# A three-stage feed-forward and attention kernel: the down projection is spread over two slices, and scaling, halves and additions change engines

## What was changed

In the fused stage the down projection of a group's chunk moves from the first slice of the next group to its second and third, two of its four parts in each. ScalarE copies each part out of PSUM times 0.5, and GpSimd adds the residual to the whole chunk. GpSimd also scales the normalised rows and makes the tokens' low half, both of which VectorE did; routing moves two slices behind. Tokens are loaded into four buffers, and the zero fill of the scatter's target is issued from the start of the stage, two parts per group, not one per group and the rest after it.

In the shared stages the down projection is split over the first two slices, and the turning of the next chunk comes a slice earlier. ScalarE scales the scatter's rows, 128 tokens at a time, spread over the slices of the first 14 chunks at most, and GpSimd only issues the sends. LATE goes from 11 to 12, so one chunk moves from f2s to f2t.

```diff
-LATE = 11
+LATE = 12
...
+        RING = 4
...
+        DOWN_AT = {1: (0, 1), 2: (2, 3)}
+        DOWN_BANK = [0, 1, 1, 0]
...
+                def body(i):
+                    for m in range(KI):
+                        at = at_slot(i, m + 2)
+                        if at:
+                            pass_on(*at)
+                        if fill:
+                            for n in range(m * PER_GROUP // KI, (m + 1) * PER_GROUP // KI):
+                                clear(PER_GROUP * i[0] + n)
+                    if not first(i):
+                        store(group(i, -1))
+                        if exists(i, 1):
+                            load_added(i[0] + 1, 1 - i[1])
...
                 if fill:
-                    for i in range(lead, s.PARTS):
-                        clear(i)
+                    for n in range(PER_GROUP * lead, s.PARTS):
+                        clear(n)
                     _, tail, zeros, filled = fill
                     tail = tail.rearrange("(p r) d -> p r d", p=P)
                     sp.dma_start(tail, zeros[:].unsqueeze(1).broadcast_to([P, tail.shape[1], D])).then_inc(filled, 16)
+                each_group(sp, body)
+                store(END)
...
+                def scale(i, k):
+                    u, n, un = seq(i, k), side(i, k), side(i, k, RING)
+                    pool.wait_ge(vare_ok, u + 1)
+                    pool.tensor_tensor(rstd[n][:], vare[n][:], neg_half[:], ALU.pow).then_inc(rstd_ok, 1)
+                    pool.wait_ge(rstd_ok, u + 1)
+                    if positive(uses(i, k)):
+                        pool.wait_ge(xn_out[n], 16 * uses(i, k))
+                        pool.wait_ge(t_ok, u - 1)
+                    hold(pool, pool_passed)
+                    for j in range(J):
+                        last = pool.tensor_scalar(xn[n][:, j, :], x[un][:, j, :], mv[n][:, j, 0:1], rstd[n][:, j:j + 1],
+                                                  ALU.subtract, ALU.mult)
+                    last.then_inc(xn_ok, 1)
...
                     pool.tensor_scalar(xT_hi[v][:], xT[side(i, 1)][:], 1.0, 0.0, ALU.mult, ALU.add).then_inc(hi_ok, 1)
...
+                    pool.wait_ge(hi_ok, c + 1)
+                    pool.tensor_tensor(xT_lo[v][:], xT[side(i, 1)][:], xT_hi[v][:].bitcast(F32), ALU.subtract).then_inc(lo_ok, 1)
...
+                def add(i):
+                    c, u, w = i
+                    pool.wait_ge(xa_in[u], 16 * w + 16)
+                    pool.wait_ge(half_ok, J * c + J)
+                    pool.tensor_tensor(y[u][:], y[u][:], xa[u][:], ALU.add).then_inc(y_ok, 1)
+
+                def body(i):
                     for m in range(KI):
                         if m == 2 and exists(i, 1):
-                            high(i, i + 1, 1 - v)
-                        at = normed_at(i, m)
+                            halves(i, i[0] + 1, 1 - i[1])
+                        if m == 3 and not first(i):
+                            add(group(i, -1))
+                        at = at_slot(i, m + 2)
                         if at:
-                            root(*at)
+                            scale(*at)
...
+                def half(i, j):
+                    c, u, w = i
+                    act.wait_ge(o_ps, J * c + j + 1)
+                    if j == 0 and positive(w):
+                        act.wait_ge(y_out[u], 16 * w)
+                    act.mul(y[u][:, j, :], psO[DOWN_BANK[j]][:, 0:D], 0.5).then_inc(half_ok, 1)
...
                         act.copy(h_hi[v][:, m, :], h[m % 2][:]).then_inc(hhi_ok, 1)
-                        at = turned_at(i, m)
-                        if at:
-                            copy_turned(*at)
-
-                copy_turned(-1, 1)
+                        if not first(i):
+                            for j in DOWN_AT.get(m, ()):
+                                half(group(i, -1), j)
+                        if exists(i, m):
+                            copy_turned(i, m)
...
                         dve.tensor_tensor(h[m % 2][:], act_g[m % 2][:], psU[m % 2][:], ALU.mult).then_inc(h_ok, 1)
-                        dve.wait_ge(hhi_ok, KI * i + m + 1)
+                        at = at_slot(i, m - 2)
+                        if at:
+                            route(*at)
+                        dve.wait_ge(hhi_ok, KI * c + m + 1)
                         dve.tensor_tensor(h_lo[v][:, m, :], h[m % 2][:], h_hi[v][:, m, :].bitcast(F32),
                                           ALU.subtract).then_inc(hlo_ok, 1)
-                        if m == 0 and positive(i):
-                            for j in range(J):
-                                add(i - 1, j, 1 - v, w if v else w - 1)
-                        if m == 2 and exists(i, 1):
-                            low(i, i + 1, 1 - v)
-                        for at, task in ((scaled_at(i, m), scale), (routed_at(i, m), route), (normed_at(i, m), norm)):
-                            if at:
-                                task(*at)
+                        at = at_slot(i, m + 2)
+                        if at:
+                            norm(*at)
...
+                def down(i, j):
+                    c, u, _ = i
                     pe.wait_ge(hlo_ok, KI * c + KI)
...
+                    bank = DOWN_BANK[j]
+                    bank_free(bank)
...
+                    former[bank] = (half_ok, J * c + j + 1)
...
-                        if m == 0 and positive(i):
-                            down(i - 1, 1 - v, former)
-                            former = {0: (y_ok, J * i - 1), 1: (y_ok, J * i)}
-                        at = routed_at(i, m)
+                        if not first(i):
+                            for j in DOWN_AT.get(m, ()):
+                                down(group(i, -1), j)
+                        if exists(i, m):
+                            turn(i, m)
+                        at = at_slot(i, m - 1)
                         if at:
-                            logits(*at, former[lg_bank(*at)])
-                            former[lg_bank(*at)] = routed(*at)
-                        at = turned_at(i, m)
-                        if at:
-                            turn(*at)
-                    return former
-
...
+        DOWN_AT = {0: (0, 1), 1: (2, 3)}
+        SENDING = min(count - 1, 14)
...
+        def rows_at(slot):
+
+            def until(n):
+                return min(s.NTL, (n * s.NTL + KI * SENDING - 1) // (KI * SENDING))
+
+            return range(until(slot), until(slot + 1))
...
-                return min(GROUPS, 2 + n * GROUPS // count)
+                return min(GROUPS, 2 + n * GROUPS // SENDING)
...
-                def scale_rows(g):
-                    u, i = g % 2, g // 2
-                    pool.wait_ge(source_in[u], 16 * i + 16)
-                    if i:
-                        pool.wait_ge(sent[u], 16 * GT * i)
-                    pool.tensor_tensor(scaled[u][:], source[u][:],
-                                       scatter[1][:, g * GT:(g + 1) * GT].unsqueeze(2).broadcast_to([P, GT, D]),
-                                       ALU.mult).then_inc(scaled_ok, 1)
-
-                def send(g):
-                    pool.wait_ge(scaled_ok, g + 1)
-                    for j in range(GT):
-                        pool.indirect_dma_start(
-                            out=scatter[0], out_offset=bass.IndirectOffsetOnAxis(ap=place[:, g * GT + j:g * GT + j + 1], axis=0),
-                            in_=scaled[g % 2][:, j, :], in_offset=None).then_inc(sent[g % 2], 16)
+                def send(t):
+                    pool.wait_ge(scaled_ok, t + 1)
+                    u = t // GT % 2
+                    pool.indirect_dma_start(
+                        out=scatter[0], out_offset=bass.IndirectOffsetOnAxis(ap=place[:, t:t + 1], axis=0),
+                        in_=scaled[u][:, t % GT, :], in_offset=None).then_inc(sent[u], 16)
...
-                    scale_rows(0)
                     pool.wait_ge(scatter[2], 16 * s.PARTS + 16)
-                    for g in range(GROUPS):
-                        if g + 1 < GROUPS:
-                            scale_rows(g + 1)
-                        send(g)
+                    for t in range(s.NTL):
+                        send(t)
...
+                def scale_row(t):
+                    u, i = t // GT % 2, t // GT // 2
+                    if t % GT == 0:
+                        act.wait_ge(source_in[u], 16 * i + 16)
+                        if i:
+                            act.wait_ge(sent[u], 16 * GT * i)
+                    act.mul(scaled[u][:, t % GT, :], source[u][:, t % GT, :], scatter[1][:, t:t + 1]).then_inc(scaled_ok, 1)
...
-                        if m == KI - 2 and not is_last(c):
+                        if m == 1 and not is_last(c):
                             hi_of(c + 1, 1 - u)
+                        if scatter:
+                            for t in rows_at(KI * c + m):
+                                scale_row(t)
...
```

(141 more changed lines are left out.)

205 lines of the change are left out of this document (68 added, 137 removed).

## What the kernel has to compute

```python
def _layernorm(x, axis=-1, eps=1e-05):
    m = jnp.mean(x, axis=axis, keepdims=True)
    v = jnp.var(x, axis=axis, keepdims=True)
    return (x - m) / jnp.sqrt(v + eps)
...
        def _swiglu(x, gw, uw, dw):
            return jax.nn.silu(x @ gw) * (x @ uw) @ dw
        b, s, h = hidden_states.shape
        x = hidden_states.reshape(-1, h)
        shared_out = _swiglu(x, shared_gate_w, shared_up_w, shared_down_w)
        logits = x @ gate_w
        topk_ids = jnp.argmax(logits, axis=-1)
        topk_val = jnp.max(logits, axis=-1)
        scores = jax.nn.sigmoid(topk_val)[:, None]
        xs = x * scores
...
        sorted_x = xs[order]
        g = _grouped_mm(sorted_x, routed_gate_w, tokens_per_expert)
        u = _grouped_mm(sorted_x, routed_up_w, tokens_per_expert)
        d = _grouped_mm(jax.nn.silu(g) * u, routed_down_w, tokens_per_expert)
        inv = jnp.argsort(order)
        routed_out = d[inv]
        return (shared_out + routed_out).reshape(b, s, h)
...
    x = x + 0.5 * _L0_ffn_ref(_layernorm(x, axis=-1), ...)
    x = x + _L0_attn_ref(_layernorm(x, axis=-1), ...)
    x = x + 0.5 * _L0_ffn_ref(_layernorm(x, axis=-1), ...)
```

## Where the time went without the edit

| | before |
|---|---|
| time, median of 3 (lowest to highest) | 5043.78 us (5031.85 to 5053.57) |
| profiled execution, its span | 5041.98 us, 5040.4 us |
| TensorE busy | 4479.6 us (89%) |
| VectorE, ScalarE, GpSimd busy | 2873.8, 1956.7, 2270.9 us |
| mean DMA rate over the span | 145 GB/s |

### Profiler output for the unedited kernel

One profiled execution on the slowest core, in us unless ns is written; L12 is line 12 of the kernel. 1 busy time (PEld: TensorE's weight loads), 2 busy tenths in 40 slices (PEclk: granted clock), 3 DMA queues, 4 the chain that ended last, 5 costly groups with the idle time before them and its releaser, 6 DMA issues. The chain is left out here.

```text
span 5040.4 us, 100176 instructions
## 1 busy us (share of the span) xinstructions
PE 4479.6 (89%) x27996; PEld 3593.7 (71%) x27997; DVE 2873.8 (57%) x8507; ACT 1956.7 (39%) x3968; POOL 2270.9 (45%) x2189
## 2 busy tenths in 40 slices
PE   7838997999996899999999999988859779999988
PEld 6737886888885566666666666657747668888877
DVE  7754443333333777777777777767765423333345
ACT  2202232333332455555555555552212223333322
POOL 1104433455554454554554554531116654555355
PEclk9969999999998999999999999998979989999999
DMA  5555444333332555455454554534526433333276
GB/s 188 180 179 171 149 155 133 116 124 121 127 128 71 160 149 150 145 148 150 145 145 144 148 150 139 154 102 149 155 87 200 163 125 125 129 116 128 88 228 221
DMA packets 532109, 729.10 MB, mean 145 GB/s; under 512 B 43633, under 2 KB 391281, under 8 KB 531825
## 3 DMA queue, kind: packets, MB, share of 16 engines
q1 hardware_dynamic: 479600, 558.30, 36.4%
q0 software_dynamic: 52224, 167.82, 10.2%
HBM read 431.29 MB, written 292.55 MB: 144 GB/s over the span
## 5 line engine op out<-in xcount | busy, mean ns | idle before, releaser
L1949 DVE CUSTOM_DVE_ANT_0 at_masked<-at_psS,at_beyond 128x256 f32<-128x256 f32 (+1 forms) x2048 | 909.9, 485 | 328.9 <-PE at_psS L2070 305.4
L1830 ACT ACTIVATE at_probT<-at_psT 128x384 f32<-128x384 f32 x1024 | 453.9, 491 | 267.9 <-PE at_psT L2088 234.9
L2070 PE MATMUL at_psS<-at_k_st,at_q_st 96*128 96x256 f32 (+1 forms) x2048 | 485.9, 320 | 7.3 <-DMA at_q_st<-stack_d 4.4
L1827 ACT ACTIVATE at_probT<-at_psT 128x512 f32<-128x512 f32 x512 | 305.9, 598 | 459.9 <-PE at_psT L2085 459.9
L1757 POOL TENSOR_SCALAR_AFFINE_SELECT at_probT<-at_probT 128x512 f32<-128x512 f32 x384 | 246.3, 641 | 472.1 <-ACT at_probT L1830 370.8
L2070 PEld LDWEIGHTS at_psS<-at_k_st,at_q_st 96*128 96x128 f32 x2048 | 393.0, 196 | 44.8 <-DVE at_nmax L1949 11.3
L2088 PE MATMUL at_psT<-at_q_st,at_k_st 98*128 98x384 f32 x1024 | 392.4, 384 | 30.5 <-ACT at_probT L1830 29.6
L2100 PE MATMUL at_psC<-at_probT,at_v_col 128*32 128x256 f32 (+1 forms) x4096 | 388.6, 451 | 4.5 <-POOL at_probT L1757 0.6
L1761 POOL TENSOR_SCALAR_AFFINE_SELECT at_probT<-at_probT 128x512 f32<-128x512 f32 x384 | 243.9, 635 | 243.4 <-ACT at_probT L1827 243.4
L2088 PEld LDWEIGHTS at_psT<-at_q_st,at_k_st 98*128 98x128 f32 x1024 | 204.4, 200 | 108.1 <-ACT at_probT L1830 97.9
L2085 PE MATMUL at_psT<-at_q_st,at_k_st 98*128 98x512 f32 x512 | 245.7, 481 | 21.2 <-DMA at_q_st<-at_mT_lo 20.2
(11 more groups left out here) (427 smaller groups left out, 13736.5 us busy)
## 6 DMA issues: line engine op xcount, KB each, us to landing
stack_d<-at_pr_hi SPq DMA_DIRECT2D x128, 512.0 KB, 2.8
at_k_st<-stack_d SPq DMA_DIRECT2D x128, 384.0 KB, 4.2
at_q_st<-stack_d SPq DMA_DIRECT2D x256, 192.0 KB, 4.9
stack_d<-at_pr_lo SPq DMA_DIRECT2D x128, 256.0 KB, 3.1
grouped_d<-zeros SPq DMA_DIRECT2D x20, 1024.0 KB, 9.8
f2e_x<-grouped_d SPq DMA_DIRECT2D x148, 128.0 KB, 2.1
routed_d<-f2e_o SPq DMA_DIRECT2D x148, 128.0 KB, 1.7
f1e_x<-grouped_d SPq DMA_DIRECT2D x144, 128.0 KB, 2.1
```

The source lines that it names most:

```text
L1827: act.activation(probT[t][:, 2 * i:2 * i + 2, 0:2 * P], bank[:].rearrange("p (h q) -> p h q", h=2), ACT.Exp).then_inc(ex_ok, 1)
L1830: act.activation(probT[t][:, i, :], bank[:, 0:3 * P], ACT.Exp).then_inc(ex_ok, 1)
L1949: last = dve.tensor_tensor_reduce(masked[(S_AT[t] + i) % S_BANKS][:, n * 2 * P:n * 2 * P + w].rearrange("p (a c) -> p a c", c=P), psS[(S_A ...
L2070: last = pe.matmul(psS[(S_AT[t] + i) % S_BANKS][:, n * 2 * P:n * 2 * P + w], q_st[g][0:ROWS, head, t * P:(t + 1) * P], k_st[g][0:ROWS, hea ...
```

## Timing with the edit

Run time went down by 3.1%.

The changed kernel takes 4880.91 us (median of four runs, 4877.91 to 4892.77); the kernel before took 5041.42 us beside it (5031.85 to 5053.57). The ratio is 0.9685, with a 95% interval of 0.9658 to 0.9712: about 160 us less, where 90 us less was forecast. The profiled execution spans 4878.0 us, with TensorE busy for 4442.2 us (91%), VectorE 2716.9, ScalarE 2084.5 and GpSimd 2548.3 us.

What follows compares the result with a forecast made beforehand. TensorE was taken to set the pace in all the stages touched, so only its idle time could be won. The terms summed to -106 us, less 16 for new waits: -90, giving 4955 us, range 4905 to 5010.

Steps and rivals of the forecast that it cites:

- an allowance for new waits: Whole sum: 16 us taken off the gain, as the fused stage leaves VectorE with long chains in each slice.
- 30 us on the second fused stage: Second fused stage: TensorE's 32.5 us of waits for VectorE's residual add and low half should mostly go, -30 us.
- GpSimd has room: Second fused stage: GpSimd, busy 30.59 of 220 us, can take over work from VectorE; no separate size given.
- The first fused stage was put at 22 us: First fused stage: -22 us, with the zero fill now competing for DMA.
- the zero fill as a burden: First fused stage: the zero fill now competes for DMA; counted within that stage's -22 us.
- The first shared stage was put at 14 us: First shared stage: 17 of 340 us idle; earlier transposes and split projections should win 14 us.
- 22 of tail: End of second shared stage: with rows scaled on ScalarE, 128 sends take about 163 us, ending before TensorE: -22 us.
- 19 of the moved chunk: Second shared stage: one chunk fewer there saves 19 us, from 104 matmuls at 1841 per 340 us.
- 9 of waits: Second shared stage: one chunk fewer also saves 9 us of waits.
- 10 us more for its added chunk: Last stage: one more chunk costs 20 us, less 10 of the 18.3 us waited for the tokens' low half.
- The prediction's way to a slower kernel: Shared and fused stages: GpSimd contention and ScalarE delays cost 1 to 2 us per chunk or group; about 5085 us; slower 0.05.

## Afterwards

### Why the time fell further than predicted

No single part makes the 160 us. In the profiled executions, 162 us apart, the two fused stages became 40.9 and 25.9 us shorter and the first two shared stages 32.5 and 62.3 us: TensorE waits less in them, and the gaps behind the first fused and the second shared stage have mostly closed. Undone one at a time in the changed kernel, the largest parts are: rows of the scatter scaled by ScalarE and not by GpSimd, 49 us, of which 45 lie in the second shared stage; the down projection of the fused stage a slice later and in halves, 36 us; the new matmul order in the shared stages, 28 us; the earlier zero fill, 20 us. Against them, GpSimd's scaling in the fused stage costs 14 us. These figures overlap, and are not a sum. The four token buffers, the tokens' low half and the addition on GpSimd, the later routing and the chunk moved to the last stage were not undone by themselves.

The forecast was 90 us less, and 70 us more came. Of these, 19 lie in the first fused stage, 18 in the first shared stage, 12 in the second and 3 in the last, and 16 are an allowance for new waits that did not come; attention, which the forecast left out, adds 10, and the second fused stage and the routed stages came out 4 and 3 us worse than forecast. The steps behind these terms, and those that erred the other way, are:

- The prediction put 30 us on the second fused stage, as TensorE waited 32.5 of 220 us for VectorE's addition of the residual and its low half of the hidden rows. It measured 25.9 us (304.8 to 278.9). Both waits are gone. With the down projection alone put back behind the first slice, the stage was 20.2 us longer.
- The step that failed in this stage is "GpSimd has room". It rested on 30.59 busy us of 220, and put no price on the new work: one scaling of 128 by 256 takes it 1260 ns, and VectorE 413. GpSimd became busy for 207.68 of 220 us, and TensorE waits 11.7 us there for its rows. With this scaling alone put back on VectorE, the stage was 7.7 us shorter still and the whole kernel took 4866.7 us. This error went the other way from those below, and so made the miss smaller.
- The first fused stage was put at 22 us, with the zero fill as a burden. It measured 40.9 us (333.0 to 292.1). The step that failed is the zero fill of the scatter's target, which the sum had as a cost alone: before, SyncE spent 30.97 us on issuing twelve parts of it behind the last store, and the stage's barrier waited for it, 36 us without a matmul. That gap was in the trace, and the sum has no term for it. With the fill alone put back, the gap was 38.6 us in place of 7.0, the matmuls took 11.7 us less, and the kernel took 4900.8 us. The burden is real, and smaller than the relief. Without the early fill the rest of the change took 21.2 us off this stage.
- The first shared stage was put at 14 us and measured 32.5 us (471.1 to 438.6). The direction was right, and the step that failed is the size of this term: 17 idle us of 340 are about 24 over the stage, and the prediction took a little over half of that, and took the busy time as fixed. TensorE's waits fell from 31 to 10 us, what is left being three single waits at the stage's start and end, and the same 2496 matmuls took 427.5 us of busy time in place of 439.6. At most some 5 of these 12 us can be put to the clock (an estimate): before, it was 0.50 for some 10 us of the stage, behind waits of 2.1 to 2.2 us for the low half of the hidden rows, and with the change it was 1.00 but for the stage's start and end. The other 7 come back with the old order of the matmuls alone, at the same clock as with the new one (434.6 us busy); why the matmuls take less in the new order is not shown. The order alone is enough for the whole gain: with GpSimd scaling the rows again, the stage stayed at 437.4 us.
- The second shared stage was put at 50 us less (22 of tail, 19 of the moved chunk, 9 of waits) and measured 62.3 us (292.8 to 230.5). The mechanism was right: the sends end before the last matmul, though first scaling to last send takes 197.3 us where 163 were forecast. The tail, TensorE's wait for the next stage's first load, went from 31.6 to 6.5 us, and between the first and the last matmul TensorE's busy time fell by 24.8 us (19 forecast for the chunk) and its idle time by 12.6 (9 forecast), so each term was somewhat too small. With GpSimd scaling the rows again, GpSimd's chain from first scaling to last send took 266 to 268 us under two pacings of its loads, and the stage 275 to 276 us in both, though the matmuls took 245.5 us in one and 231.6 in the other: there the chain sets the stage's length. So 45 us hang on the engine that scales. The other 18 us came even with GpSimd scaling: its chain was 284.6 us long before, with 21.0 us of waits for the rows' loads within the stage, and 2.5 us of such waits with the moved chunk and the new order. What each of these two is worth was not measured.
- The last stage was put at 10 us more for its added chunk and measured 6.7 us (231.3 to 238.0). TensorE's wait for the tokens' low half fell from 18.3 to 2.5 us, more than the 10 us that were counted; its wait for the low half of the hidden rows, which was not in the sum, rose from 4.1 to 12.2 us.
- The 16 us taken off for new waits, as the fused stages would leave VectorE with long chains, did not come: in 220 us of the second fused stage TensorE waited 0.2 us for VectorE. The wait that is left there is for GpSimd, and its cost is inside the stage's figure above.
- The prediction's way to a slower kernel, in which ScalarE's scaling of rows holds up the activations, did not occur: in the first shared stage TensorE waited for nothing between start and end, with 128 scalings of 503 ns on ScalarE.

Of the profiled executions' difference of 162 us, 10 lie in attention, whose code is the same and which took anything from 1784 to 1797 us in these kernels. The three kernels in which GpSimd scales the scatter's rows have the longest (1790.0 to 1796.9 us), the five in which ScalarE does 1783.7 to 1787.9. With one profiled execution of each that is a hint; whether the change has a part in these 10 us stays open.

### What to carry to other kernels

Ahead of giving an engine more work, price that work on that engine: an idle share tells how much room there is, not how much is needed. Look at the gaps between stages as well as at the stages: a queue of DMA issues at a stage's end holds the barrier though no engine computes, and can be moved to where others run. Where an operation that blocks for long stands beside a tight chain, either moving it to another engine or giving the chain a slice of slack took the wait away here, and the second took away another wait too.

### What the hardware showed

GpSimd scaled 128 by 256 elements with two operands per partition in 1260 ns, though 128 by 1024 with constants took it 1046 ns. The Trainium skill ("GPSIMD Engine Reference", 4.1 Engine selection) has operations with one input at roughly line rate there; the form with constants, about 1 ns for each of 1024 elements of a partition, agrees; that with operands per partition, about 5 ns for each of 256, does not, and the measurement decides.

A subtraction of VectorE that begins while GpSimd works can last until GpSimd is done. In the first shared stage of the kernel before, the 96 low halves of the hidden rows have a median of 693 ns and a longest of 3895 ns. Timeline around one of the long ones:

```profile
481.35 3.90 DVE L992 TENSOR_TENSOR f1s_h_lo<-f1s_h,f1s_h_hi 128x512 fp32r<-128x512 f32 x1 [0.69 <-ACT f1s_h_hi L943]
...
481.10 3.60 POOL L878 TENSOR_TENSOR f1s_scaled<-f1s_source,f_score 128x2048 f32<-128x2048 f32 x1 [22.31 <-DMA f1s_source<-xn_d]
...
485.30 0.39 PE L1034 MATMUL f1s_psO<-f_sw_hi,f1s_h_hi 128*128 128x256 f32 x1 [2.15 <-DVE f1s_h_lo L992]
```

It starts 0.25 us behind GpSimd's scaling, ends 0.55 us after it, and TensorE waits 2.15 us for it. The Trainium skill ("SBUF — State Buffer", SBUF: two separate sides) calls the port pair of the two engines an exclusive lock and not a split of bandwidth; this row agrees. With the new order of matmuls and GpSimd's scaling, the longest low half in that stage was still 3871 ns, and TensorE waited for a low half of the hidden rows only once, 2.2 us at the stage's end, as it does in the changed kernel.
